# Padding small products and rewriting the order strings in a transformer tower on one Trainium2 core

## The chip, the cores and the metric

The kernel runs on one core of a Trainium2 chip. The metric is the device time of one execution in microseconds (us). Below, PE is TensorE, DVE VectorE, ACT ScalarE and POOL GpSimd. The kernel before was timed three times: 5163.71, 5164.55 and 5167.16 us, median 5164.55.

## The reference

Thirty-two images of 256x256 become 257 tokens of 256 channels each. Two transformer layers follow. Every layer keeps its input (`h = h + f(layernorm(h))`).

```python
h = haar_tokens(x)                       # 3 Haar levels, softmax-weighted details, merged back
h = concat([cls_tok, h], axis=1)         # T = 257 tokens of 256 channels

def attn0(x):                            # 16 heads of 64, 4 key/value groups
    q, k, v = rmsnorm(x @ wq.T), rmsnorm(x @ wk.T), x @ wv.T
    s = q @ k.T / 8 + slope[head] * (key - query)   # causal, window of 128
    return (softmax(s) @ v) @ wo.T

def ffn0(x):                             # one scale for each token, rounded to fp8
    s = max(amax(abs(x), -1), 1e-12) / 448
    return (fp8(x / s) * s) @ (w * wscale).T + b

def attn1(x):                            # 16 heads of 16, no mask
    q, k = rope(layernorm(x @ wq)), rope(layernorm(x @ wk))
    return (softmax(q @ k.T / 4) @ v) @ wp.T + b

def ffn1(x):                             # a shared gated unit and top-2 of 8 experts
    out = silu(x @ sw1.T) * (x @ sw3.T) @ sw2.T
    return out.at[flat_idx].add(routed(x))          # flat_idx < 8: the first rows alone
```

## The kernel before, in words

Channels lie on the 128 partitions (two blocks of 128), tokens along the free axis. Where tokens must lie on partitions they are cut into tiles of 86, 86 and 85 rows. The sixteen heads of a layer are worked off one or two at a time through eight PSUM banks.

The work on an image is cut into six parts of fixed numbers of steps (`STRETCHES`, L104): `token` (Haar levels, their weights), `first` (norm 0, q/k/v projections of layer 0, rough scores), `att0` (scores, softmax, context, output of layer 0), `middle` (norm 1, fp8 product, norm 2, q/k/v of layer 1, rotary part, rough scores), `att1` (attention of layer 1) and `last` (norm 3, the gated unit). All engines walk through the same two strings, `ORDER_0` and `ORDER_1` (L106 and L108): each letter lets one part go one step further (`weave`, L122). `ORDER_0` mixes att0 of image i (letter a), middle of i-1 (m), last of i-2 (l) and token of i+1 (t). `ORDER_1` mixes att1 of i-1 (b) and first of i+1 (f). A round is one pass through both strings. The strings alone set the order on every engine; within it an engine waits on semaphores that the others count up.

Rough scores are a bfloat16 pass of queries by keys ahead of the exact scores: only each query's maximum is taken from them, and it is subtracted ahead of the exponential. In layer 0 they are products of one tile of keys with 64 rows, head 2j on partitions 0 to 63 and head 2j+1 on 64 to 127 (tile `qkb`; maxima on DVE, L1504, into `mtok`). In layer 1 DVE writes keys masked for a pair of heads (`rough_keys`, L1594), PE multiplies two blocks of 128 queries of each head by them, and DVE takes the maximum (L1609).

The layer norms get 1/sqrt on DVE as a chain of eleven small instructions (`root`, L1426 to L1431), from variances that PE has summed into one column a tile; PE then spreads the result to 128 partitions ("wide": three products by `ident` on `small`), and DVE multiplies by it (L1447). The same chain serves the q/k norms: in layer 1, roots for groups of heads are turned (`root1` by `ident`) and spread by four products by `expand` before the rotary products by `rotate`. Each chain waits until the next count of one semaphore shared by all roots.

Names used below: `smalla` and `smallb` (root tiles of norms 0 and 3, and of norms 1 and 2), `qks` (roots of the q/k norm of layer 0), `rec` (the token image, turned on PE at L728 and copied into `h` by ACT at L1187), `vx` (values), `sumsel` (gathers sums of probabilities), `pick` with `posk`/`posq` (position bias and shift), `u` (work tile of the rotary part; before it, the absolute maxima), `sq` and `fs` (work tiles of the fp8 rounding, L1537 to L1550), `xna`, `xnb` (normalized inputs), `lg` (gate scores). In layer 1 the token number 256 is one over two blocks of 128 and is treated apart (`vlast`, `qlast`, `klast`, `pklast`: the last row).

## Time and profile before

| | before |
|---|---|
| median of three runs | 5164.55 us |
| the profiled execution | 5130.8 us |
| its span | 5129.0 us |
| mean granted clock of TensorE | 0.917 |
| PE busy | 4511.7 us (88%), 34597 products |
| DVE busy | 2565.6 us (50%) |
| ACT busy | 1589.8 us (31%) |
| POOL busy | 756.4 us (15%) |
| the chain that ended last, by engine | PE 70%, DVE 17%, issue 6%, ACT 6% |

Busy time of PE includes what it spends at half clock, so a busy PE is not a fast one; the granted clock is given apart. "Idle" and "wait" are PE standing still for the named instruction of another engine. A window is a stretch of the span, in us from its start. The loop of 29 rounds runs from 394.75 to 4685.43.

### The profile page before, as it was taken

Reading aid. Unit: us, or ns where it says so; the run is one execution under the profiler, and the core shown is the slowest. Engines: PE = TensorE matmul, PEld = TensorE weight load, DVE = VectorE, ACT = ScalarE, POOL = GpSimd, SP = SyncE. Lnnn points to the kernel's source line nnn. Section 1 sums busy time; section 2 is a strip of 40 time slices with the busy share of each in tenths; the row PEclk is TensorE's granted clock in tenths of the full one; section 3 lists DMA queues with packets and bytes.
Section 4 is the critical chain, followed back from the end, with each engine's and each line's share of the span. In section 5 each row is a group of like instructions: output and inputs, shape, how many; then the busy total and the mean of one; then the engine's idle time right before and its main releaser. Section 6 shows DMA issues by size and latency. Waiting matters only on the chain.

```text
span 5129.0 us, 94519 instructions
## 1 busy us (share of the span) xinstructions
PE 4511.7 (88%) x34597; PEld 3038.4 (59%) x34597; DVE 2565.6 (50%) x7614; ACT 1589.8 (31%) x3425; POOL 756.4 (15%) x1764
## 2 busy tenths in 40 slices
PE   4799999999999999999999999999999999999737
PEld 2556666666556666666666666566666656665425
DVE  3355545545554554455545545555554455555342
ACT  1233332333333223333332333333223333332101
POOL 2111111101111111111111101111111111110000
PEclk8799999999999999999999999999999999999766
DMA  1000000000000000000000000000000000000000
GB/s 65 3 3 5 5 5 5 5 3 5 3 5 5 5 5 3 5 3 5 5 5 5 5 3 5 3 5 5 5 5 3 5 3 5 3 3 3 3 29 1
DMA packets 19319, 33.04 MB, mean 6 GB/s; under 512 B 3306, under 2 KB 12912, under 8 KB 18336
## 3 DMA queue, kind: packets, MB, share of 16 engines
q1 hardware_dynamic: 10528, 19.19, 1.2%
q10 hardware_dynamic: 8448, 8.42, 0.6%
q8 instruction: 320, 5.24, 0.4%
q14 instruction: 23, 0.19, 0.0%
HBM read 19.11 MB, written 8.50 MB: 5 GB/s over the span
## 4 chain that ended last, share of the span: by engine, by line
PE 70%; DVE 17%; issue 6%; ACT 6%; ACTq 1%; DMA 0%; SPq 0%; DVEq 0%; POOL 0%; POOLq 0%
PE PS L681 69%; DVE t_mtok L1504 3%; DVE t_mtok L1609 3%; ACT t_h L1187 1%; ACT t_att L1228 1%; DVE t_cena L1439 1%; ACT t_qk L1198 1%; DVE t_u L1575 1%; PE PS L728 1%; ACT t_qk L1199 1%; DVE t_qk L1496 1%; DVE t_smalla L1427 1%; ACT t_att L1294 1%; DVE t_y L1514 1%; DVE t_rsum L1520 1%
## 5 line engine op out<-in xcount | busy, mean ns | idle before, releaser
L1228 ACT ACTIVATE t_att<-PS 86x470 f32<-86x470 f32 x512 | 280.4, 554 | 441.0 <-PE PS L681 440.3
L681 PE MATMUL PS<-t_qr,t_km 64*128 64x256 f32 x2048 | 333.3, 417 | 24.0 <-ACT t_att L1294 22.3
L1504 DVE TENSOR_REDUCE t_mtok<-PS 86x2 f32<-86x172 f32 (+2 forms) x768 | 309.3, 465 | 80.8 <-PE PS L681 80.8
L1609 DVE TENSOR_REDUCE t_mtok<-PS 128x2 f32<-128x512 f32 x512 | 327.6, 684 | 25.9 <-PE PS L681 23.9
L613 POOL TENSOR_TENSOR t_sq<-t_sq 128x258 f32<-128x258 f32 x256 | 173.2, 677 | 1087.5 <-ACT t_sq L1200 1080.2
L1294 ACT ACTIVATE t_att<-PS 128x1024 f32<-128x1024 f32 x256 | 261.6, 1022 | 200.4 <-PE PS L681 199.7
L681 PE MATMUL PS<-t_att,t_vx 86*64 86x214 f32 (+2 forms) x3072 | 304.8, 340 | 1.9 <-ACT t_att L1228 1.9
L681 PEld LDWEIGHTS PS<-t_qk 64*86 64x86 f32 x3072 | 236.3, 165 | 114.0 <-issue 93.4
L681 PE MATMUL PS<-t_qkb 64*128 64x256 bf16 (+3 forms) x2560 | 243.0, 261 | 66.5 <-DVE t_mtok L1609 58.7
L681 PE MATMUL PS<-t_y,t_wo 128*128 128x257 f32 x1024 | 295.8, 412 | 0.0
L681 PE MATMUL PS<-t_qk 64*86 64x214 f32 (+2 forms) x3072 | 295.0, 329 | 0.0
L681 PEld LDWEIGHTS PS<-t_att,t_vx 86*64 86x64 f32 x3072 | 222.1, 154 | 99.7 <-issue 54.3
L1426 DVE TENSOR_SCALAR t_qks<-PS 86x6 f32<-86x6 f32 x32 | 5.1, 160 | 548.9 <-PE PS L681 548.9
L671 POOL PARTITION_ALL_REDUCE t_u<-t_xnb x32 | 63.3, 1979 | 1330.8 <-DVE t_xnb L1447 1330.8
L681 PEld LDWEIGHTS PS<-t_qkb 64*86 64x86 bf16 (+2 forms) x2560 | 92.7, 108 | 271.4 <-issue 190.5
L681 PE MATMUL PS<-t_xna,t_wq 128*128 128x257 f32 x1024 | 243.8, 392 | 1.6 <-DVE t_xna L1447 1.6
L627 POOL TENSOR_SCALAR t_rec<-t_avg,t_w 128x8 f32<-128x8 f32 x32 | 10.3, 321 | 1522.4 <-DVE t_w L1481 1522.4
L681 PEld LDWEIGHTS PS<-t_qr,t_km 64*128 64x128 f32 x2048 | 160.8, 192 | 105.9 <-ACT t_att L1294 43.3
L681 PEld LDWEIGHTS PS<-t_xna,t_wq 128*128 128x128 f32 x1024 | 192.6, 193 | 47.8 <-issue 19.5
L681 PE MATMUL PS<-t_h,t_ones 128*128 128x257 f32 x512 | 139.6, 405 | 91.3 <-DVE t_h L1654 44.8
L681 PEld LDWEIGHTS PS<-t_y,t_wo 128*128 128x128 f32 x1024 | 178.0, 193 | 62.6 <-issue 27.7
L1273 ACT ACTIVATE t_shift<-PS 16x256 bf16<-16x256 f32 x64 | 23.9, 373 | 609.4 <-PE PS L681 608.6
(305 smaller groups left out, 8939.2 us busy)
## 6 DMA issues: line engine op xcount, KB each, us to landing
t_img<-in_x SPq DMA_DIRECT2D x32, 256.0 KB, 2.6
out_tokens<-t_osb ACTq DMA_DIRECT2D x32, 172.0 KB
out_tokens<-t_osb ACTq DMA_DIRECT2D x32, 85.0 KB
t_wq<-in_wq SPq DMA_DIRECT2D x1, 1024.0 KB
t_wo<-in_wo SPq DMA_DIRECT2D x1, 1024.0 KB
t_wq<-in_ew SPq DMA_DIRECT2D x1, 1024.0 KB, 6.9
t_wo<-in_ew SPq DMA_DIRECT2D x1, 1024.0 KB, 9.0
t_ew<-in_ew SPq DMA_DIRECT2D x1, 1024.0 KB, 12.1
```

The lines of the kernel that those rows point to most:

```text
L613: add = G.tensor_tensor(into, into, sq[:, n, :], op=ALU.add)
L671: pool.partition_all_reduce(amax, n1.xn[:, :, :], P, ABSMAX).then_inc(absmax_done.sem, 1)
L681: return pe.matmul(o, l, r, start=start, stop=stop, skip_group_check=loose)
L728: m = pe.transpose(PS[0:64, 5 + r // 4, (r % 4) * P:(r % 4 + 1) * P], rec[:, 168 + 64 * r:168 + 64 * (r + 1)], ident[:, :])
L1187: cp = A(dst, src, ACT.Copy)
L1198: A(qk[0:64, 8 + g, 0:T], src, ACT.Copy)
L1199: A(qk[64:P, 8 + g, 0:T], src, ACT.Copy)
L1228: A(pr0[:, h % 6, :], PS[0:TT, h % 2, 0:W0], ACT.Exp).then_inc(probs0.sem, 1)
L1294: A(pr1[:, 2 * n % 8:2 * n % 8 + 2, :, :], PS[:, 0:2, :].rearrange("p b (t n) -> p b t n", t=2), ACT.Exp).then_inc(probs1.sem, 1)
L1427: ch.step(V.tensor_scalar(y.bitcast(I32), v.bitcast(I32), -0.5, 1597463007.0, ALU.mult, ALU.add))
L1504: m = V.tensor_reduce(mtok[0:TT, t, 2 * j:2 * j + 2], PS[0:TT, b:b + 2, kc:kc + kn], axis=AX_X, op=ALU.max)
L1609: V.tensor_reduce(mtok1[:, :, h:h + 1], PS[:, 4 + h % 2, :].rearrange("p (t n) -> p t n", t=2), axis=AX_X, op=ALU.max).then_inc(rowmax1.se ...
```

## The change

Seven things are changed; the arithmetic stays the same but for terms that are zero.

1. **Order.** Both order strings are rewritten; the numbers of steps are unchanged.
2. **Small products at full size.** `collect`, `spread`, `mtok`, `vlast`, `pklast`, `qlast`, `klast` and the bfloat16 identity get rows or columns of zeros, so that the products that use them have 128 rows or fill 128 columns. `expand` goes from 32 to 96 rows, its other operand `root96` is written by DVE as a product with a mask, in place of a copy. The product of `vlast` becomes four, one a head.
3. **Rough scores of layer 0 on 128 rows.** The keys lie twice in `qkb`, once with zeros in the upper and once in the lower 64 partitions (two copies by ACT where there was one).
4. **Rough scores of layer 1 on 128 rows.** Keys are masked for one head each, by 16 copies of ACT in a ring of four, in place of eight on DVE for pairs.
5. **Transposes.** `rec` is turned by four transposes of 128 columns in place of eight of 64; ACT copies the result out in eight pieces in place of four.
6. **Root signals.** Each root chain waits for its own semaphore.
7. **Tables.** The wider tables are loaded once: `collect` and `spread` 256 KB each in place of 32, `expand` 192 in place of 64, and `tilemask` 99 KB.

Instruction by instruction the new strings do this at the three places that matter below. The first is PE at the start of a round, around the wide products of norm 3 (`ident` by `smalla`); `qk` are exact scores of layer 0, `att` by `vx` the context product. Before:

```order
L681 MATMUL PS<-t_qk 86x85 x2
L681 MATMUL PS<-t_ident,t_smalla 128x86 x2
L681 MATMUL PS<-t_ident,t_smalla 128x85
L819 ISA
L681 MATMUL PS<-t_att,t_vx 64x214 x2
L681 MATMUL PS<-t_att,t_vx 64x171 x2
L681 MATMUL PS<-t_att,t_vx 64x85 x2
L681 MATMUL PS<-t_att,t_sumsel 32x214 x4
L681 MATMUL PS<-t_att,t_sumsel 32x171 x4
L681 MATMUL PS<-t_att,t_sumsel 32x85 x4
```

and now:

```order
L685 MATMUL PS<-t_qk 86x85 x2
L822 ISA
L685 MATMUL PS<-t_att,t_vx 64x214 x2
L685 MATMUL PS<-t_att,t_vx 64x171 x2
L685 MATMUL PS<-t_att,t_vx 64x85 x2
L685 MATMUL PS<-t_att,t_sumsel 32x214 x4
L685 MATMUL PS<-t_att,t_sumsel 32x171 x4
L685 MATMUL PS<-t_att,t_sumsel 32x85 x4
L685 MATMUL PS<-t_ident,t_smalla 128x86 x2
L685 MATMUL PS<-t_ident,t_smalla 128x85
```

The wide products have moved behind six context products and twelve sums. The second place is PE in the middle of the round, where the roots of layer 1 (`root`) are turned and expanded, `dots` are the logits of the next image's tokens, and the rotary products (`u` by `rotate`) begin. Before:

```order
L681 MATMUL PS<-t_qk 86x85 x2
L681 MATMUL PS<-t_root,t_expand 128x257
L819 REGISTER_ALU
L681 MATMUL PS<-t_att,t_vx 64x214 x2
L681 MATMUL PS<-t_att,t_vx 64x171 x2
L681 MATMUL PS<-t_att,t_vx 64x85 x2
L681 MATMUL PS<-t_root,t_expand 128x257
L717 REGISTER_ALU
L681 MATMUL PS<-t_dots,t_ones 128x10
L681 MATMUL PS<-t_root,t_expand 128x257 x2
L681 MATMUL PS<-t_u,t_rotate 128x257 x3
```

and now:

```order
L721 REGISTER_ALU
L685 MATMUL PS<-t_dots,t_ones 128x10
L813 REGISTER_ALU
L685 MATMUL PS<-t_posk,t_pick 86x470 x2
L685 MATMUL PS<-t_root,t_expand 128x257 x4
L685 MATMUL PS<-t_u,t_rotate 128x257
L685 MATMUL PS<-t_qk 86x214 x2
L685 MATMUL PS<-t_qk 86x171 x2
L685 MATMUL PS<-t_qk 86x85 x2
L685 MATMUL PS<-t_u,t_rotate 128x257 x2
```

The four expand products stand in one row behind the picks of a head, the logits ahead of them, and the scores and the context of that head have moved behind them. The third place is DVE early in the round, behind the root chain of norm 3. Before:

```order
L1431 SCALAR_TENSOR_TENSOR t_smalla<-t_smalla 86x3
L1447 TENSOR_TENSOR t_xna<-t_cena,PS 128x514
L1537 TENSOR_TENSOR t_sq<-t_u 128x257
L84 REGISTER_ALU
L1538 TENSOR_SCALAR t_sq<-t_sq 128x257
L84 REGISTER_ALU
L1539 TENSOR_SCALAR t_sq<-t_sq,t_w8s 128x257
L1540 RECIPROCAL t_sq<-t_sq 128x257
```

and now:

```order
L1457 SCALAR_TENSOR_TENSOR t_smalla<-t_smalla 86x3
L1564 TENSOR_TENSOR t_sq<-t_u 128x257
L84 REGISTER_ALU
L1565 TENSOR_SCALAR t_sq<-t_sq 128x257
L84 REGISTER_ALU
L1566 TENSOR_SCALAR t_sq<-t_sq,t_w8s 128x257
L1567 RECIPROCAL t_sq<-t_sq 128x257
L84 REGISTER_ALU
L1474 TENSOR_TENSOR t_xna<-t_cena,PS 128x514
```

The input of the gates (`xna`) is now written behind the scale and the reciprocal of the fp8 rounding. In `ORDER_1` two copies of ACT change places: the first of Q to bfloat16 now stands ahead of the last exponential of layer 1, and the two of K stand ahead of the one before it; and PE's exact scores and context of layer 1 lie further apart between the projections. The last wait of `ORDER_0`, for the exponentials of the last row, now stands behind the last output product of layer 0 and the last scores.

```diff
-ORDER_0 = ("mlmlamaaammlammalalaamamllmalaamllmlmlmmaaalaltttmaammttmamtat"
+ORDER_0 = ("mmlamamaalmlmaaaalmamlaamlmllaamllmamalmallmalmatammtattmtmmta"
-ORDER_1 = ("ffbbbfbfbbfbfbbbbfbbbbbfffbbbffffbfffffffbbfbbbbbbfbbbfffbbffb"
+ORDER_1 = ("ffbbfbbfbbffbbbbbfbbbbfffbffffffffbbfffbbbbfbbbbfbfbbbffbbbfbf"
...
-        collect = table("collect", [P, 4, H])
-        spread = table("spread", [H, 4, P])
+        collect = table("collect", [P, 4, P])
+        spread = table("spread", [P, 4, P])
-        expand = table("expand", [32, 4, P])
+        expand = table("expand", [96, 4, P])
+        tilemask = table("tilemask", [96, T])
+        identw = sb("identw", [P, P], BF16)
-        qkb = sb("qkb", [P, 12, T], BF16)
+        qkb = sb("qkb", [P, 16, T], BF16)
-        mtok = sb("mtok", [TT, 3, H])
+        mtok = sb("mtok", [TT, 3, P])
-        root32 = sb("root32", [32, T])
+        root96 = sb("root96", [96, T])
-        vlast = sb("vlast", [H, H, 32])
+        vlast = sb("vlast", [P, H, 32])
-        pklast = sb("pklast", [H, T])
+        pklast = sb("pklast", [P, T])
...
@@ TensorE, first @@
-                for r in range(8):
-                    m = pe.transpose(PS[0:64, 5 + r // 4, (r % 4) * P:(r % 4 + 1) * P],
-                                     rec[:, 168 + 64 * r:168 + 64 * (r + 1)], ident[:, :])
+                for r in range(4):
+                    m = pe.transpose(PS[:, 5, r * P:(r + 1) * P], rec[:, 168 + P * r:168 + P * (r + 1)], ident[:, :])
...
                         for r in range(2):
-                            m = mm(PS[0:tn, ROUGH[j % 2] + r, kc:kc + kn], qkb[64 * r:64 * r + 64, j, t0:t0 + tn],
-                                   qkb[64 * r:64 * r + 64, 8 + j // 2, k0:k0 + kn], False, t == 2)
+                            m = mm(PS[0:tn, ROUGH[j % 2] + r, kc:kc + kn], qkb[:, j, t0:t0 + tn],
+                                   qkb[:, 8 + 4 * r + j // 2, k0:k0 + kn], False, t == 2)
...
-                    m = mm(PS[96:96 + H, 4, t0:t0 + tn], mtok[0:tn, t, :], ident[0:tn, 0:tn])
+                    m = mm(PS[:, 4, t0:t0 + tn], mtok[0:tn, t, :], ident[0:tn, 0:tn])
@@ TensorE, middle @@
-                    m = mm(PS[0:32, 4, t0:t0 + tn], root1[:, 0, t, :], ident[0:TT, 0:tn])
+                    m = mm(PS[0:96, 4, t0:t0 + tn], root1[:, 0, :, :].rearrange("p t n -> p (t n)"), ident[0:TT, 0:tn])
-                    mm(PS[:, 4 + n % 2, 0:T], expand[:, n, :], root32[:, :]).then_inc(qk1_wide.sem, 1)
+                    mm(PS[:, 4 + n % 2, 0:T], expand[:, n, :], root96[:, :]).then_inc(qk1_wide.sem, 1)
-                    m = mm(PS[0:H, 4, 0:T], qlast[:, c, :], qr[:, 2 + c, :], c == 0, c == C - 1)
+                    m = mm(PS[:, 4, 0:T], qlast[:, c, :], qr[:, 2 + c, :], c == 0, c == C - 1)
...
-                    pe.wait_ge(kmb_ready.sem, kmb_ready.at(i, h // 2 + 1))
-                    rows = slice(64 * (h % 2), 64 * (h % 2) + 64)
+                    pe.wait_ge(kmb_ready.sem, kmb_ready.at(i, h + 1))
                     for t in range(2):
-                        m = mm(PS[:, 4 + h % 2, 256 * t:256 * t + 256], q1b[rows, h // 8, t * P:(t + 1) * P],
-                               kmb[rows, h // 2 % 4, :])
+                        m = mm(PS[:, 4 + h % 2, 256 * t:256 * t + 256], q1b[:, h // 8, t * P:(t + 1) * P],
+                               kmb[:, h % 4, :])
@@ TensorE, att1 @@
-                    mm(PS[:, 2 + g % 2, 0:T], vlast[:, 4 * g:4 * g + 4, :], pklast[:, :], False, True,
-                       loose=True).then_inc(pv1.sem, 1)
+                    for h in heads:
+                        k = 32 * (h % 4)
+                        m = mm(PS[k:k + 32, 2 + g % 2, 0:T], vlast[:, h, :], pklast[:, :], False, True, loose=True)
+                    m.then_inc(pv1.sem, 1)
...
-                    mm(PS[:, n % 2, 0:T], spread[:, n, :], rz[:, :]).then_inc(rz_wide.sem, 1)
+                    mm(PS[:, n % 2, 0:T], spread[:, n, :], rsum[:, :]).then_inc(rz_wide.sem, 1)
@@ ScalarE, first @@
-                    cp = A(dst, src, ACT.Copy)
+                    for odd in range(2):
+                        src = PS[64 * odd:64 * odd + 64, 5, :].rearrange("p (r q n) -> p r q n", r=4, q=4)[:, :, cg, :]
...
+                        cp = A(dst, src, ACT.Copy)
...
-                A(qkb[:, 8:12, :], qk[:, 8:12, 0:T], ACT.Copy).then_inc(qk0_bf16.sem, 1)
+                for r0, n in ((0, 8), (64, 12)):
+                    A(qkb[r0:r0 + 64, n:n + 4, :], qk[r0:r0 + 64, 8:12, 0:T], ACT.Copy).then_inc(qk0_bf16.sem, 1)
@@ ScalarE, middle @@
+                def rough_keys(h):
+                    if h >= 4:
+                        act.wait_ge(rowmax1.sem, rowmax1.at(i, h - 3))
+                    A(kmb[:, h % 4, :], qr[:, 2 + h // 8, 0:256], ACT.Copy, scale=headmask[:, h // 8, h:h + 1])\
+                        .then_inc(kmb_ready.sem, 1)
...
@@ VectorE @@
-            def root(ch, y, v, w, x, sums, eps, done):
-
-                wait_next(dve, n_due, roots_due)
+            def root(ch, i, y, v, w, x, sums, eps, due, done):
+
+                dve.wait_ge(due.sem, due.at(i, 1))
...
-                V.tensor_copy(root32[:, :], PS[0:32, 4, 0:T]).then_inc(root1_copied.sem, 1)
+                V.tensor_tensor(root96[:, :], tilemask[:, :], PS[0:96, 4, 0:T], op=ALU.mult).then_inc(root1_copied.sem, 1)
...
-                def rough_keys(n):
-                    V.tensor_scalar(kmb[:, n % 4, :], qr[:, 2 + n // 4, 0:256], pairmask[:, n % 4:n % 4 + 1], None,
-                                    ALU.mult).then_inc(kmb_ready.sem, 1)
-
-                rough_keys(0)
-                rough_keys(1)
...
-                    if h % 2 == 0 and h + 4 < H:
-                        rough_keys(h // 2 + 2)
```

## Rows read from the trace of the kernel before

In a row of windows stand: the stretch, its length, busy us of PE, PE's weight loads, DVE, ACT and POOL (each with its instructions), the granted clock of PE (1.00 is full), the DMA share and GB/s. Of the two stretches of 3.40 us at half clock in the long round one is shown; the other is 2401.00 to 2404.40.

**Rows 1.** Windows: one short round, one long round, all 29 rounds.

```profile
2020.14:2166.80 146.66, 134.21 (x1053) 90.64 (x1053) 76.85 (x233) 48.65 (x106) 23.64 (x55) 0.95 0.02 5
2313.52:2463.92 150.40, 138.90 (x1053) 92.45 (x1053) 76.90 (x233) 48.76 (x106) 23.55 (x55) 0.92 0.02 5
394.75:4685.43 4290.68, 3941.02 (x30538) 2650.12 (x30538) 2228.55 (x6723) 1412.78 (x3074) 680.21 (x1577) 0.94 0.02 5
```

**Rows 2.** Waits of PE in the loop: us in total, times, longest.

```profile
PE PS L681 <- DVE t_mtok L1609: 52.6, 60, 1.1
PE PS L681 <- DVE t_smalla L1431: 44.3, 29, 1.6
PE PS L681 <- DVE t_h L1654: 42.0, 29, 1.6
PE PS L681 <- ACT t_h L1187: 37.6, 29, 1.3
PE PS L681 <- DVE t_qks L1431: 31.8, 29, 1.1
PE PS L728 <- DVE t_h L1526: 31.5, 29, 1.1
PE PS L681 <- ACT t_sq L1200: 30.5, 58, 0.7
```

**Rows 3.** Windows of the short round: around both half-clock stretches, and the rough scores.

```profile
2035.40:2042.60 7.20, 6.59 (x45) 4.27 (x45) 4.04 (x20) 3.16 (x8) 0.62 (x2) 1.00 0.01 2
2042.60:2046.00 3.40, 3.40 (x13) 1.85 (x14) 3.30 (x10) 0.37 (x1) 2.94 (x11) 0.50 0.00 0
2125.50:2131.40 5.90, 4.38 (x21) 3.15 (x20) 2.13 (x4) 0.47 (x1) 0.00 (x0) 1.00 0.01 3
2138.20:2141.60 3.40, 1.88 (x19) 1.58 (x18) 2.22 (x10) 0.56 (x1) 1.58 (x1) 0.99 0.00 0
2141.60:2151.80 10.20, 10.20 (x68) 7.41 (x68) 5.67 (x12) 1.72 (x5) 0.00 (x0) 0.50 0.01 2
```

**Rows 4.** Windows of the long round at half clock.

```profile
2336.10:2342.90 6.80, 6.80 (x45) 3.42 (x43) 5.16 (x13) 1.15 (x3) 5.87 (x20) 0.50 0.00 0
2353.20:2356.60 3.40, 3.40 (x11) 1.97 (x11) 1.76 (x5) 0.00 (x0) 0.00 (x1) 0.50 0.00 0
```

**Rows 5.** Timeline of PE in the short round: start, us, instruction [idle before <- releaser].

```profile
2039.49 0.70 PE L681 MATMUL PS<-t_root,t_expand 32*128 32x257 f32 x2
2040.50 0.69 PE L681 MATMUL PS<-t_root,t_expand 32*128 32x257 f32 x2 [0.31 <-DVE t_z L1471]
2140.79 0.91 PE L681 MATMUL PS<-t_ident,t_smalla 86*128 86x86 f32 x6 [1.52 <-DVE t_smalla L1431]
2110.77 0.41 PE L681 MATMUL PS<-t_qkb 64*86 64x86 bf16 x6
2111.10 0.64 PE L681 MATMUL PS<-t_att,t_v1x 128*32 128x256 f32 x8
2052.33 0.40 PE L681 MATMUL PS<-t_qkb 64*128 64x256 bf16 x4
```

**Rows 6.** Groups of instructions: count | busy, mean ns | idle before, releaser.

```profile
L1594 DVE TENSOR_SCALAR t_qkb<-t_qr,t_pairmask 128x256 bf16<-128x256 f32 x256 | 94.1, 378 | 0.0
L1209 ACT ACTIVATE t_qkb<-t_qk 128x1028 bf16<-128x1028 f32 x32 | 34.0, 1061 | 118.5 <-DVE t_qk L1496 118.5
L1540 DVE RECIPROCAL t_sq<-t_sq 128x257 f32<-128x257 f32 x32 | 56.2, 1757 | 0.0
L1187 ACT ACTIVATE t_h<-PS 64x256 f32<-64x256 f32 x128 | 79.5, 621 | 114.0 <-PE PS L728 112.9
L1294 ACT ACTIVATE t_att<-PS 128x1024 f32<-128x1024 f32 x256 | 261.6, 1022 | 200.4 <-PE PS L681 199.7
L1609 DVE TENSOR_REDUCE t_mtok<-PS 128x2 f32<-128x512 f32 x512 | 327.6, 684 | 25.9 <-PE PS L681 23.9
```

**Rows 7.** Window in the load phase, when nothing else runs.

```profile
10.00:20.00 10.00, 0.00 (x0) 0.00 (x0) 0.00 (x0) 0.00 (x0) 0.00 (x0) 1.00 1.05 348
```

More of the change, by code:

```diff
@@ L1267, in middle @@
                 A(q1b[:, :, :], qr[:, 0:2, :], ACT.Copy).then_inc(q1b_ready.sem, 1)
+                def rough_keys(h):
[3 more added lines that the diff above has]
+                        .then_inc(kmb_ready.sem, 1)
                 yield
+                for h in range(4):
+                    rough_keys(h)
                 yield
-                yield from idle(8)
+                for h in range(4, H + 4):
+                    if h < H:
+                        rough_keys(h)
+                    if h % 2:
+                        yield
                 act.wait_ge(max1_turned.sem, max1_turned.at(i, 1))
@@ L1275, in middle @@
                 act.wait_ge(last_scores.sem, last_scores.at(i, 1))
-                A(pklast[:, :], PS[0:H, 5, 0:T], ACT.Exp).then_inc(last_probs.sem, 1)
+                A(pklast[0:H, :], PS[0:H, 5, 0:T], ACT.Exp).then_inc(last_probs.sem, 1)
                 A(pqlast[:, :, :], PS[:, 4, 0:2 * H].rearrange("p (t h) -> p t h", t=2), ACT.Exp)\
@@ L1363, in _ @@
             setup(V.memset(vx[:, :, :, :], 0.0))
+            setup(V.memset(mtok[:, :, :], 0.0))
+            setup(V.memset(mtok1[:, :, :], 0.0))
+            setup(V.memset(qlast[:, :, :], 0.0))
+            setup(V.memset(klast[:, :, :], 0.0))
+            setup(V.memset(identw[:, :], 0.0))
+            setup(V.memset(rsum[:, :], 0.0))
             setup(V.memset(v1x[:, :, :, :], 1.0))
+            setup(V.memset(vlast[:, :, :], 0.0))
+            setup(V.memset(pklast[:, :], 0.0))
             setup(V.memset(shift1[:, :], 0.0))
             setup(V.memset(qk[:, :, T:TP], 0.0))
+            setup(V.memset(qkb[:, 8:16, :], 0.0))
             setup(V.memset(sq[:, :, T:TP], 0.0))
@@ L1443, in layernorm @@
                 yield
-                root(ch, *[nm.small[:, k, :] for k in range(4)], PS[0:TT, nm.var_bank, 0:3], 1e-5, nm.root_done)
+                root(ch, i, *[nm.small[:, k, :] for k in range(4)], PS[0:TT, nm.var_bank, 0:3], 1e-5, nm.var_done,
+                     nm.root_done)
                 yield
@@ L1490, in first @@
                 yield from idle(13)
-                root(ch, *[qks[:, k, :] for k in range(4)], PS[0:TT, 7, 0:6], 1e-6, qk0_root)
+                root(ch, i, *[qks[:, k, :] for k in range(4)], PS[0:TT, 7, 0:6], 1e-6, qk0_sums, qk0_root)
                 ch.end()
@@ L1818, in tables @@
     own = hd[None, None, :] == 4 * np.arange(4)[None, :, None] + k[:, None, None] // 32
-    t["collect"] = (own & (k[:, None, None] % 32 == 16)).astype(np.float32)
+    t["collect"] = np.zeros((P, 4, P), np.float32)
+    t["collect"][:, :, 0:H] = own & (k[:, None, None] % 32 == 16)
     tile_head = 8 * np.arange(4)[None, :, None] + k[None, None, :] // 16
-    t["expand"] = (np.arange(32)[:, None, None] == tile_head).astype(np.float32)
-    t["spread"] = own.transpose(2, 1, 0).astype(np.float32)
+    t["expand"] = (np.arange(96)[:, None, None] % 32 == tile_head).astype(np.float32)
+    t["tilemask"] = (np.arange(96)[:, None] // 32 == np.arange(T)[None, :] // TT).astype(np.float32)
+    t["spread"] = np.zeros((P, 4, P), np.float32)
+    t["spread"][0:H] = own.transpose(2, 1, 0)
     rot = np.zeros((P, P), np.float32)
```

66 lines of the change are left out of this document (33 added, 33 removed).

## The prediction, made before the changed kernel was run

> **What bounds the kernel now.** I read the page first: PE is busy 88% of the span and no other engine half of it, and the chain that ended last is 70% PE. So the end is set by PE: by its products, by its waits, and by its clock. The windows come next [rows 1]: 29 rounds take 4290.68 us, 147.95 each, 84% of the span. A short round takes 146.66, of which PE is busy 134.21, so it waits 12.45; a long one takes 150.40 at a lower granted clock, with the same 1053 products. By their length 19 rounds are short and 10 long. Third, what PE waits for [rows 2]: the seven rows sum to 270.3 us, 9.3 a round, each a fixed place (29 or twice 29 times).
>
> Fourth, the clock. In the short round it is at 0.50 (1.2 GHz of 2.4) twice. Drop A, 10.20 us from 2141.60, comes right behind a stretch in which PE worked 1.88 of 3.40 us; drop B, 3.40 us from 2042.60, behind one in which it worked 6.59 of 7.20 [rows 3]. What ran there [rows 5]: ahead of A one-column variance products, a 1.52 us wait for `smalla` and the wide products behind it; ahead of B the expand products of 32 rows and the ten-column logits. Against that, 2125.50 to 2131.40 with 4.38 of 5.90 busy on products of 128 rows stays at 1.00. The long round is at half clock for 6.80 and twice 3.40 us ahead of its own A [rows 4], which I take as long as the short round's, so 10.2 us more than the short one; it is 3.74 us longer [rows 1]. So half clock costs 0.37 us for each of its us; where PE never waits in it, as in A and B (busy 10.20 of 10.20, 3.40 of 3.40), up to 0.50.
>
> **The change part by part**, in us a round, negative is gain.
>
> *Wide products of norm 3 behind a context and twelve sums (first place of the order).* The context and sums ran right behind the wide ones, 2.7 us of work even in drop A; ahead of them they fill the 1.52 us wait: −1.5. With the stretch ahead filled, A should go; its 10.20 us of unbroken work would take half: −5.1 (bounds: 0 if the clock still falls, −5.1). What is late next: DVE writes `xna` behind the fp8 scale and its reciprocal, 1.76 us [rows 6] and three small ones (about 1.1 by the same width at 0.38 each, the nearest row being the 0.378 of L1594). These 2.9 us stood behind `xna` before. The gates and the gated unit wait for `xna`, and the fp8 product for what follows it; scores of a head lie between. I put 1.6 as exposed (bounds 0, since the score step may cover it, and 2.9). Step: −5.0.
>
> *Expand on 96 rows, in one row with the picks ahead (second place).* Products have the same columns, so the same 0.69 to 0.70 for two passes [rows 5]; I take no price for 96 rows (bounds −0.2 and +0.3 for four). B's half clock is gone: −1.7 (bounds 0, −1.7). The 0.31 wait for `z` goes, 9.1 us in all being a third of a us a round; a wait for the logits' DVE steps may come: together −0.3. The mask product of DVE replaces a copy of the same 257 columns: 0. Step: −2.0.
>
> *The three more drops of long rounds.* They lie in the stretches that the same edits fill. 10 of 29 rounds by 3.74: −1.3 (bounds 0, −1.3).
>
> *Rough scores of layer 1.* DVE loses eight key products, 8 by 0.378 = 3.0 [rows 6]; it is what PE waits for here (L1609: 52.6 in all, 1.8 a round) since each maximum takes 0.684, sixteen 10.9. ACT takes sixteen copies of half a microsecond or so; it is busy 48.65 of 146.66, and its exponentials of layer 0 stand between. PE's products of 64 rows ran two heads side by side (0.40 for four, [rows 5]); on 128 rows they can't: +0.8 (bounds 0, and +3.2 if each of 16 heads took 0.2 more, all beside no wait). The L1609 wait falls by the keys, 3.0 at most, but `wo` products that filled it are partly moved: −1.2. The wait for `h` at L1654, 42.0 in all, 1.4 a round, ends the string; behind it now the last scores and the exponentials of the last row are the last to come: −0.3. Step: −0.7 (bounds −3, +2.5).
>
> *Transposes and `rec`.* Four for eight: −0.5 by half of eight short products with their loads. ACT copies: four of 0.621 = 2.5 [rows 6] become eight; each has half the elements, and I take 0.37 (fixed part as in the other short rows, between 0.31, half, and 0.62, none saved): 3.0, +0.5, at a place where PE waits 1.3 for them (L1187: 37.6 in all). The wait for L1526 (31.5) ahead of the transposes stays. Step: −0.1 (bounds −0.5, +2.5).
>
> *The order of `first`.* Exact scores of layer 1 no longer stand between projections 2 and 3, and a score stands between the square sums and the q/k norm: waits of 30.5 (L1200) and 31.8 (`qks`), 2.1 a round, go: −2.1 (bounds 0, −2.1). Two ACT copies of K for one: the cost of one is 1.06 [rows 6], and a copy on 64 partitions of the same length costs the same, so +1.06; they and Q's copy stand ahead of exponentials of 1.02 [rows 6], for which PE's next scores wait: +1.1. Queued behind them on ACT are these exponentials alone. Rough scores of layer 0: six products took 0.41 and what follows begins 0.33 after they began, pairs side by side [rows 5]; each of eight pairs in a row costs up to 0.2 more: +1.6 (bounds 0, +3.2). The wide turn of `mtok` +0.3; the last row's values in four products on their own columns against one: −0.3, and I let 0.3 of the rough scores' cost lie beside DVE's maxima. Step: +0.3 (bounds −3, +4).
>
> *Root signals.* A chain no longer waits for the count of an unrelated one. No row names such a wait apart: 0.
>
> Sum: −5.0 −2.0 −1.3 −0.7 −0.1 +0.3 = −8.8. The order is new everywhere, and waits open where I can't read them; in rounds where each edit worked one short drop of 3.4 us may be left, at 0.37 to 0.50 its 1.3 to 1.7. Allowance +1.3. So −7.5 a round, 140.4 where 147.95 stood, and −218 in 29.
>
> Outside the loop lie 838 us of the span: one whole round and some incomplete ones. I take two rounds' worth, −15. Loads: 224+224+128+99 = 675 KB more, at 348 GB/s [rows 7] 2.0 us, and some fills on DVE: +3. Sum −230: 5130.8 becomes 4901. The median of the runs is 1.0066 times the profiled time (5164.55 by 5130.8); −230 by that is −232, and so **4933**.
>
> A page bears on what moves the clock. Drop B shows a half clock behind 6.59 of 7.20 us busy. The Trainium skill, "TensorE: Matmul & The Clock Gate", section "Part 1: The HAM clock gate (the "warmup" mystery)", says the gate is set by how busy the PE has been recently; by that alone A would go and B, in a busy stretch, would stay. The trace agrees at A and speaks against it at B. It makes a rival of its own below.
>
> **The rivals.**
>
> *All drops go.* The allowance is not needed: −8.8 by 29 is −255, with −12 outside −267, by 1.0066 −269: 4896. For it: every drop of [rows 3, 4] that I looked at follows a stretch that the change fills or widens. Against: new waits.
>
> *The clock follows busy time alone, and zero rows change nothing.* A goes, by its filled wait; B (1.7) and the long rounds' drops (1.3) stay: −5.8 a round, −168−12, by 1.0066 −181: 4983. For it: A. Against: B's 6.59 of 7.20, and the 4.38 of 5.90 that kept full clock.
>
> *The clock does not move at all.* Only waits go: −8.8 less the clock's −8.1, and no 1.6 exposed where the clock is slow, −2.3 a round; −67−5, 5092. For it: products with more rows cost and give no work, and nothing in the trace shows that they count.
>
> *Slower: new waits draw the clock down.* The long K copies ahead of the exponential make PE stand 1.8 us before a score of layer 1; `xna` behind the reciprocal makes it stand 1 to 1.6 ahead of the gates. At A, 1.52 of waiting came with 10.20 us at half clock, 5.1 lost. One such drop leaves 3.7 of the 8.8; from the second on the sum is above zero: −8.8+10.2 = +1.4, by 29 +41, +3 for the loads: 5164.55+44+2 = 5211 with two in the rounds outside. For it: A's size. Against: the waits that go are 3.6 a round and lie next to the drops.
>
> **How the numbers follow.** Forecast 4933: 0.40. All drops gone, 4896: 0.25. Busy time alone, 4983: 0.10. Clock unmoved, 5092: 0.14. Slower, 5211: 0.11. A measurement tells 0.2%, 10 us, from no change. The range: below 4896 the exposed 1.6 and K's 1.1 may be covered, −2.7 by 29 half of the time −39: 4860 at the lower end; at the upper it takes in the case of the unmoved clock with some of its cost, 5110, and leaves out the slower one and its neighbourhood. The likeliest one's own range is 4890 to 4975. Faster by over 0.2%: all but the last case, less 0.03 from the edge of the unmoved clock: 0.86; within: 0.03; slower: 0.11.
>
> **What would show it.** Mean clock of the loop 0.97 or more where 0.94 stood; no wait for `smalla` over 0.3; the windows with expand at 1.00 and no half clock in the 10 us behind the wide products of norm 3; rounds of about 140 and of one length. The fp8 step: a new wait of PE for `xna` or the fp8 rounding of about 1 to 2 us a round. The K copies: a wait for the exponential of layer 1 of about 1.8. Rough scores: their products take longer, and the wait for the maxima of L1609 is below 1.0 a round. Wrong I would be by half clock at new places, by rough scores that cost over 3 us each layer, or by a PE busy time that has not fallen under 130 us a round.

## The result and the profile after

The changed kernel takes 4821.14 us (median of four runs, 4819.40 to 4821.33) against 5164.13 before: a ratio of 0.9334, 95% interval 0.9318 to 0.9350. It is faster by 343 us where 231 were forecast; 4821 lies below the range of 4860 to 5110. In later measurements the kernel before read 5143 to 5156 and the changed one 4824.8, a ratio of 0.9383 (0.9364 to 0.9403); the variants below are compared by their medians with 4821 to 4825, and each has its ratio.

| | before | after |
|---|---|---|
| span of the profiled execution | 5129.0 | 4819.5 |
| mean granted clock | 0.917 | 0.942 |
| PE busy, products | 4511.7, 34597 | 4251.7, 35237 |
| DVE / ACT busy | 2565.6 / 1589.8 | 2507.6 / 1882.3 |
| chain by engine | PE 70%, DVE 17% | PE 73%, DVE 13% |

The windows of the changed kernel, in the columns of [rows 1]: first the same 29 rounds (28 of the loop and the whole one behind it), then three rounds by themselves.

```profile
374.36:4386.66 4012.30, 3708.49 (x31117) 2755.90 (x31117) 2170.91 (x6485) 1677.25 (x3683) 678.36 (x1577) 0.97 0.02 5
1635.88:1771.74 135.86, 125.28 (x1075) 93.54 (x1074) 74.82 (x224) 57.85 (x127) 23.76 (x55) 0.99 0.02 5
2051.20:2188.71 137.51, 126.98 (x1075) 94.55 (x1074) 75.00 (x224) 57.82 (x127) 23.51 (x55) 0.98 0.02 5
1912.19:2051.20 139.01, 128.43 (x1075) 95.32 (x1073) 74.91 (x224) 57.84 (x127) 23.48 (x55) 0.96 0.02 5
```

A round takes 138.36 where it took 147.95: -9.59. Adding up the trace's stretches at 0.50, half clock fell from 17.30 us a round to 8.94. PE never waits in them, so work at full clock is busy time less half of that: 3941.02/29 - 8.65 = 127.24 before, 3708.49/29 - 4.47 = 123.41 now. The rest of a round is waiting: 12.06 before, 10.47 now. So the 9.59 are 4.18 of clock, 1.59 of waits and **3.83 of work that PE no longer does**, though it has 20 products more a round (35237 against 34597 in 32 images). The last is what the forecast did not have. Work, here and below, is what is left of PE's busy time when every stretch of half clock is counted at half its length.

The waits of PE in the same window (us in all, times, longest):

```profile
PE PS L685 <- ACT t_att L1313: 64.0, 30, 2.2
PE PS L685 <- ACT t_h L1192: 59.1, 29, 2.0
PE PS L685 <- DVE t_h L1673: 44.7, 28, 1.7
PE PS L685 <- ACT t_att L1234: 26.9, 58, 2.4
PE PS L685 <- DVE t_xna L1474: 26.2, 29, 1.0
PE PS L685 <- DVE t_mtok L1628: 24.4, 58, 0.6
PE PS L732 <- ACT t_pqlast L1296: 24.2, 29, 0.8
```

Against [rows 2], the waits for `smalla`, `qks` and the square sums (44.3, 31.8, 30.5) are gone, that for the maxima of layer 1 went from 52.6 to 24.4, and the transposes wait for the last row (`pqlast`, 24.2) where they waited for `h` (31.5). Four have grown or are new: the exponential of layer 1 behind the two copies of K (12.7 before), the eight copies of the token image (37.6 before), the exponential of layer 0 (L1234; 14.5 before), and `xna` behind the reciprocal.

Two places of the timeline show the work. First the changed kernel in layer 0's rough scores: the start of a row to the start of the next is what a step costs.

```profile
2127.04 0.56 PE L685 MATMUL PS<-t_posq,t_pick 128*86 128x471 bf16 x2
2127.43 0.58 PE L685 MATMUL PS<-t_qkb 128*86 128x86 bf16 x6
2127.85 0.56 PE L685 MATMUL PS<-t_posq,t_pick 128*86 128x471 bf16 x2
```

Picks and rough scores of two heads take 0.39 + 0.42 = 0.81. The same picks and products before, from the same view of the short round:

```profile
2109.38 0.59 PE L681 MATMUL PS<-t_posq,t_pick 128*86 128x471 bf16 x2
2109.91 0.40 PE L681 MATMUL PS<-t_qkb 64*86 64x86 bf16 x6
2110.24 0.59 PE L681 MATMUL PS<-t_posq,t_pick 128*86 128x471 bf16 x2
```

They took 0.53 + 0.33 = 0.86. The rough scores are dearer by what side by side had saved, and the picks, whose code is untouched, are cheaper by more. Next comes where the half clock now is, first in the round of 139.01, then in that of 137.51:

```profile
1944.20:1948.10 3.90, 1.86 (x16) 1.19 (x12) 0.00 (x0) 3.79 (x9) 0.00 (x0) 1.00 0.00 0
1948.10:1958.40 10.30, 10.30 (x80) 6.14 (x78) 3.01 (x14) 3.06 (x5) 0.00 (x0) 0.51 0.01 2
2118.90:2122.30 3.40, 3.40 (x20) 2.01 (x17) 0.44 (x2) 2.40 (x4) 0.00 (x0) 0.50 0.00 0
2156.30:2159.80 3.50, 3.50 (x11) 2.29 (x10) 2.80 (x7) 1.10 (x3) 0.00 (x0) 0.52 0.00 0
```

The first drop (1948.10) is as long as A, behind a stretch in which PE waited 2.04 of 3.90 us for the eight image copies of ACT, the place of a wait that the change made longer. The next round waits there just as long and keeps the full clock; it has two short drops instead, one 0.7 us behind the end of the 2.20 us wait for the exponential behind K, one 1 us behind the end of the 0.90 us wait for `xna`. The two kinds of round take turns through most of the loop.

### The profile page after: what moved, and what is told of

It reads as the page before. It is cut to its first block, busy times and chain, and to the rows that moved or that the text cites. A ratio compares the mean times of both kernels' runs of the same rounds, so it can differ in the third digit from the quotient of the medians.

```text
span 4819.5 us, 95845 instructions
## 1 busy us (share of the span) xinstructions
PE 4251.7 (88%) x35237; PEld 3152.0 (65%) x35237; DVE 2507.6 (52%) x7368; ACT 1882.3 (39%) x4097; POOL 754.6 (16%) x1764
## 4 chain that ended last, share of the span: by engine, by line
PE 73%; DVE 13%; issue 6%; ACT 6%; ACTq 1%; SPq 0%; DMA 0%; POOL 0%; DVEq 0%; POOLq 0%
PE PS L685 73%; ACT t_h L1192 2%; DVE t_mtok L1531 2%; DVE t_sq L1567 1%; ACT t_att L1234 1%; DVE t_mtok L1628 1%; DVE t_rsum L1547 1%; DVE t_qk L1523 1%; ACT t_att L1313 1%; DVE t_smalla L1453 1%; DVE t_xna L1474 0%; ACT t_qkb L1215 0%; DVE t_h L1673 0%; PE PS L732 0%; SPq L511 0%
## 5 line engine op out<-in xcount | busy, mean ns | idle before, releaser
L685 PE MATMUL PS<-t_qr,t_km 64*128 64x256 f32 x2048 | 362.1, 446 | 76.4 <-ACT t_att L1313 75.0
L1234 ACT ACTIVATE t_att<-PS 86x470 f32<-86x470 f32 x512 | 280.8, 555 | 293.2 <-PE PS L685 290.0
L685 PE MATMUL PS<-t_qkb 128*128 128x256 bf16 (+3 forms) x2560 | 322.8, 256 | 27.3 <-DVE t_mtok L1628 27.3
L1278 ACT ACTIVATE t_qkb<-t_qr,t_headmask 128x256 bf16<-128x256 f32 x512 | 249.9, 507 | 197.5 <-DVE t_mtok L1628 180.3
L685 PEld LDWEIGHTS PS<-t_qkb 128*86 128x86 bf16 (+2 forms) x2560 | 224.0, 116 | 137.7 <-issue 26.3
L685 PEld LDWEIGHTS PS<-t_qk 64*86 64x86 f32 x3072 | 215.5, 151 | 105.8 <-issue 93.2
L685 PE MATMUL PS<-t_att,t_vx 86*64 86x214 f32 (+2 forms) x3072 | 261.7, 305 | 12.4 <-ACT t_att L1234 12.4
L685 PE MATMUL PS<-t_qk 64*86 64x214 f32 (+2 forms) x3072 | 267.0, 306 | 0.5 <-DVE t_z L1498 0.5
L685 PE MATMUL PS<-t_y,t_wo 128*128 128x257 f32 x1024 | 265.9, 382 | 0.0
L685 PEld LDWEIGHTS PS<-t_att,t_vx 86*64 86x64 f32 x3072 | 196.9, 136 | 90.7 <-issue 35.4
L685 PEld LDWEIGHTS PS<-t_h,t_ones 128*128 128x128 f32 x512 | 91.2, 193 | 164.4 <-ACT t_h L1192 80.0
```

The costliest lines, as they stand in the source:

```text
L685: return pe.matmul(o, l, r, start=start, stop=stop, skip_group_check=loose)
L1234: A(pr0[:, h % 6, :], PS[0:TT, h % 2, 0:W0], ACT.Exp).then_inc(probs0.sem, 1)
L1278: A(kmb[:, h % 4, :], qr[:, 2 + h // 8, 0:256], ACT.Copy, scale=headmask[:, h // 8, h:h + 1])\
```

## The experiments

In the kernel the price reads about 0.09 us: from its start to the next, a pick of 471 columns took 0.292 (median) ahead of a 64-row product before and takes 0.199 ahead of one of 128 rows now. R: the clock falls behind stretches of products with few rows as well as behind waits. Against them N: no such price, and B: busy time alone moves the clock.

The figures by the round of the variants are means over 28 rounds, between the same two points of each trace. There the changed kernel has 123.42 us of work, 10.52 of waits and 8.78 of half clock a round.

**By itself** (`modes`): seven stretches of products with no waits.

```diff
+ for name, kinds, count in STRETCHES:
+     for n in range(70): mm(n, full, 128, 128)
+     for n in range(count): mm(n, tiles[name], *kinds[n % len(kinds)])
```

> No part of the computation: it writes zeros, and TensorE runs products of 257 float32 columns with no waits between them. Seven stretches, each behind 70 products of 128 rows: 100 of 64 rows, 100 of 16 rows, 128 and 64 rows in turn, 128 and 16 rows in turn, 100 of 16 result columns, 128 and 16 result columns in turn, 200 of 64 rows in the lower and upper half in turn. Theory M: a product alone of its kind takes 0.43 us in every uniform stretch whatever its rows, one in a stretch of two kinds in turn 0.43 + 0.09 = 0.52 (100 of them 52 us against 43), and the halves in turn 0.22. Rival N: 0.43 in turn too. Theory R: the clock falls in the stretch of 16 rows, though the engine never rests, and not in that of 16 result columns only if columns of the result don't count; rival B (busy time alone): full clock throughout.

Timeline (start, us, products; each of 257 float32 columns stands as two):

```profile
85.07 30.60 PE L52 MATMUL PS<-t_full,t_w 128*128 128x257 f32 x140
41.54 43.60 PE L52 MATMUL PS<-t_half,t_w 64*128 64x257 f32 x200
115.60 81.83 PE L52 MATMUL PS<-t_few,t_w 16*128 16x257 f32 x200
230.00 62.88 PE L52 MATMUL PS<-t_alt,t_w 128*128 128x257 f32 x200
323.25 111.10 PE L52 MATMUL PS<-t_alt,t_w 128*128 128x257 f32 x200
466.32 43.51 PE L52 MATMUL PS<-t_cols,t_w 128*16 128x257 f32 x200
540.20 58.35 PE L52 MATMUL PS<-t_altcols,t_w 128*128 128x257 f32 x200
629.01 43.60 PE L52 MATMUL PS<-t_pairs,t_w 64*128 64x257 f32 x400
```

and windows (here without a column for ACT) of the stretches of 64 rows, of 16 rows once the clock has fallen, of 128 and 64 rows in turn, of 128 and 16 rows in turn, and of 16 result columns:

```profile
42.00:85.00 43.00, 43.00 (x200) 36.89 (x198) 0.00 (x0) 0.00 (x0) 1.00 0.00 1
124.00:197.00 73.00, 73.00 (x172) 56.27 (x170) 0.00 (x0) 0.00 (x0) 0.50 0.00 0
231.00:292.80 61.80, 61.80 (x198) 28.99 (x196) 0.00 (x0) 0.00 (x0) 1.00 0.00 1
323.50:434.00 110.50, 110.50 (x200) 48.04 (x198) 0.00 (x0) 0.00 (x0) 0.52 0.00 0
466.50:509.70 43.20, 43.20 (x200) 19.21 (x198) 0.00 (x0) 0.00 (x0) 1.00 0.00 0
```

A product among its own kind takes 0.436 with 128 rows and with 64 (30.60/70, 43.60/100). With 128 and 64 rows in turn it takes 0.629, with 128 and 16 result columns in turn 0.584: 0.19 and 0.15 more for each change, at full clock. M stands and N falls; I had expected 0.09, half of it. Each float32 product is two passes, and the starts of the single passes show where the 0.19 lies: with 128 and 64 rows in turn the last pass ahead of a change takes 0.307 to 0.310 from its start to the next, where it takes 0.217 in a uniform stretch, and the first pass behind a change takes 0.321. So some 0.09 lies at the change, the 0.09 of the kernel's picks, which are one pass each, and another 0.10 inside the float32 product behind it. (Ahead of the second pass of 16 result columns it is 0.227, so there the second part is all but missing.) In the kernel before, the first of two such passes on 128 rows and columns takes 0.321 behind a change and 0.216 elsewhere (medians): the kernel pays both parts. Side by side is real too: 200 halves in 43.60. And the stretch of 16 rows falls to half clock with PE busy 73.00 of 73.00, and so does the one of 128 and 16 rows in turn (0.52, busy 110.50 of 110.50), where 64 rows and 16 result columns keep 1.00: R stands for rows, and B falls. All of `modes` is one execution. The Trainium skill, "TensorEngine Tiling (Array Packing)", section "Key Properties", says that changing the tiling mode drains the TensorE; by that rule the trace agrees.

**One padding undone at a time**, the new order and all else kept. Rough scores of layer 0 back on 64 rows (the planes of K hold each head where it was, so only the slices change):

```diff
-  qkb[:, j, t0:t0 + tn], qkb[:, 8 + 4 * r + j // 2, k0:k0 + kn]
+  qkb[64 * r:64 * r + 64, j, t0:t0 + tn], qkb[64 * r:64 * r + 64, 8 + 4 * r + j // 2, k0:k0 + kn]
```

> The changed kernel (4821.1 us), but the rough score products of layer 0 run on 64 rows again, heads side by side; ScalarE's two copies of K, the order and all else stay. Theory M (PE pays about 0.09 us each time two products in a row differ in their number of rows or columns by class: 128, 64, up to 32): 15 more changes a round cost 15 x 0.093 = 1.4 us, side by side gives back 1.6 us, so PE's own work changes by -0.2 a round and the time stays at 4815 plus or minus 12, with the picks ahead (posq by pick) dearer again by 0.9 us a round. Rival N (no such price): 1.6 us a round less, 31 rounds, 4772. On top of either, if products with few rows count less for the clock (theory R), half clock grows by one or two short drops a round: up to +1.5 a round, 4860.

Measured: 4822.55 us (0.9369, 0.9352 to 0.9386), the same as the changed kernel. The timeline:

```profile
2140.24 0.41 PE L685 MATMUL PS<-t_qkb 64*86 64x86 bf16 x6
2140.58 0.60 PE L685 MATMUL PS<-t_posq,t_pick 128*86 128x471 bf16 x2
2141.10 0.40 PE L685 MATMUL PS<-t_qkb 64*86 64x86 bf16 x6
```

The picks are back at 0.52, the scores at 0.34, together the 0.86 of before. Work is 123.33 a round against 123.41, with 69 changes against 54. M holds to 0.1 us a round; N's 4772 is 50 away.

Rough scores of layer 1 on the 64 rows of their head:

```diff
-  q1b[:, h // 8, t * P:(t + 1) * P], kmb[:, h % 4, :]
+  q1b[rows, h // 8, t * P:(t + 1) * P], kmb[rows, h % 4, :]     # rows = 64 * (h % 2) and on
```

> The changed kernel, but the rough score products of layer 1 run on the 64 rows that hold their head; keys still come from ScalarE for one head each. Theory M: 14 more changes a round cost 1.3 us, side by side gives back 0.8: +0.5 a round, 4836. Rival N: -0.8 a round, 4796. Theory R adds up to 1.5 a round of clock.

Measured: 4787.07 (0.9307, 0.9288 to 0.9326): faster, where M said slower. M's own term is there: work 124.21, +0.80, with `wo` and the sums' products dearer by 1.36 and the scores cheaper by 0.77. The clock outweighs it: 3.53 us of half clock a round in place of 8.78, one short drop in every round, and all rounds of 136.5. The drops lie elsewhere in these rounds, of another length; I couldn't have read that ahead.

Roots on 32 partitions, expanded by 32 rows (so their turn, too, has 32 result columns in place of 96):

```diff
-  m = mm(PS[0:96, 4, t0:t0 + tn], root1[...96 columns...], ident[0:TT, 0:tn])
+  m = mm(PS[0:32, 4, t0:t0 + tn], root1[:, 0, t, :], ident[0:TT, 0:tn])
-  expand[:, n, :], root96[:, :]
+  expand[0:32, n, :], root96[0:32, :]
```

> The changed kernel, but the roots of layer 1 are turned onto 32 partitions, copied by VectorE without the mask, and expanded by products of 32 rows. Theory M: 2 more changes a round, +0.2 us, 4827. Theory R (rows count for the clock): the half clock behind the expand products that was seen before comes back, 3.4 us or more a round, +1.3 to +1.7, 4865 to 4880. Rival B (busy time alone moves the clock): no more half clock than the 8.9 us a round of the changed kernel, 4827.

Measured: 4873.76 (0.9467, 0.9449 to 0.9485). Work 123.32, no dearer; half clock 12.80 a round. Windows of one round, ahead of and in the drop:

```profile
1372.00:1380.20 8.20, 8.06 (x91) 6.03 (x90) 5.63 (x24) 2.28 (x6) 0.00 (x0) 1.00 0.01 2
1380.20:1387.10 6.90, 6.90 (x24) 4.12 (x25) 3.90 (x15) 2.40 (x6) 3.85 (x15) 0.51 0.00 0
```

Drop B is back in 18 of 29 rounds, from 2 to 4 us behind the logits, with PE busy 8.06 of 8.20 us ahead of it; the changed kernel has no drop there in any. R stands in the kernel itself: the 96 rows against 32 (and 96 columns in the turn of the roots) are what took B away, and `modes` has rows, not result columns, bring the clock down.

The other small products back at 16 rows or columns:

```diff
-  spread[:, n, :], rsum[:, :]
+  spread[0:H, n, :], rsum[0:H, :]
-  collect[:, g, :], mtok[0:tn, t, :], mtok1[:, t, :], qlast[:, c, :], klast[:, c, :], identw[:, :]
-  and the last token's values, broadcast to 128 columns
+  the same, 16 columns each; vlast[0:H, 4 * g:4 * g + 4, :], pklast[0:H, :] in one product
```

> The changed kernel, but the products by spread and by the last row's values have 16 rows again, and those that gather sums (collect), the last row's scores and the turned maxima fill 16 columns. Theory M: 17 more changes a round cost 1.6 us, 4870. Rival N: nothing, 4821. Theory R would add half clock in the stretch of the spread and output products; rival B none.

Measured: 4912.84 (0.9545, 0.9529 to 0.9562). Work 124.81 with 73 changes, +1.40 where M had 1.6; half clock 12.92, +4.1. M stands; M alone gave 4870, and the rest is half clock. That this is R is not shown: I had put it in the stretch of the spread and output products, and no drop lies there. The drop behind the image copies has become longer instead, up to 17.1 us, and of what ran in it only the last row's values had their rows changed (one product of 16 rows for four of 128).

```profile
1986.70:2003.70 17.00, 17.00 (x96) 11.39 (x97) 4.23 (x17) 4.75 (x7) 0.00 (x0) 0.50 0.00 1
```

**Order and padding apart.** The changed kernel with both old strings, with the old `ORDER_1` alone, and the new strings with all four paddings undone. Each edit is the strings or the sum of the edits above; ScalarE's copies, the transposes and the root signals stay changed in all of them:

```diff
- ORDER_0, ORDER_1 = the new strings
+ ORDER_0, ORDER_1 = those of the kernel before      (old_order; order1_old: ORDER_1 alone)
```

> The changed kernel with the two order strings of the kernel before; all padding, copies and signals stay. Theory M and R: the gain of the products (3.8 us of work a round) and of VectorE's lost keys (about 1) stays, the waits that the new strings fill come back with the long half clock behind the wait for smalla; only the half clock behind the expand products stays away. About 148.0 - 3.8 - 1.0 - 1.5 = 141.7 a round, 4965. Rival (the order is the whole gain): 5150 or more.

> The changed kernel with the new string for the first half of the round (att0, middle, last, token) and the old one for the second (att1, first). Theory: the waits for the square sums and the roots of the q/k norm (2.1 us a round in the kernel before) return in part, those of the first half stay filled: +1.5 to +2.5 a round, ratio 0.943 to 0.950. Rival (the first string alone keeps the clock up, the second does nothing): 0.933.

> The changed kernel with its new strings, but every padded product back at its small size (rough scores of both layers on 64 rows, expand on 32, spread and the last row on 16, collect and the turned maxima on 16 columns); ScalarE's copies, the transposes and the signals stay. If the four undone parts add up as their single runs did (0.0035 - 0.0027 + 0.0133 + 0.0211 in the ratio to the kernel before): 0.969, 5003. Theory M gives 46 more changes, +4.3, less 2.4 of side by side: +2.0 a round of work, and R some 8 us more of half clock, +3.5. Rival (order is the whole gain): 4821.

Measured: `old_order` 5127.97 (0.9965, 0.9948 to 0.9982), `order1_old` 4892.20 (0.9516, 0.9495 to 0.9536), `order_only` 4968.57 (0.9668, 0.9642 to 0.9695). The paddings on the old order give 0.35% alone: my 4965 was wrong by 163. Work does fall (124.10 a round), but waits rise to 15.39 and half clock stays at 16.82. Its waits:

```profile
PE PS L685 <- ACT t_h L1192: 54.8, 28, 2.0
PE PS L685 <- DVE t_mtok L1628: 47.3, 112, 0.6
PE PS L685 <- ACT t_att L1313: 47.0, 35, 2.2
PE PS L685 <- DVE t_smalla L1457: 42.7, 28, 1.6
PE PS L685 <- DVE t_klast L1617: 26.1, 28, 0.9
```

The old fixed waits are all there, and the copies that the paddings need are added to them. The new strings without the paddings give 3.3%: work 125.31, waits 10.31, half clock 14.02. (The four single runs added up to 5003; 4969 came out.)

This run also divides the 3.83 us of lost work. It has 102 changes of class, as good as the 103 of before, and 1.93 us less work; the four paddings then take 48 changes and 1.89 us more away, side by side paid for. So half of the lost work is theory M's. Of the other half 0.40 lies in the transposes and 0.54 in layer 1's rough products, which take 3.11 from start to start in place of 3.65 in the same shapes; the rest is spread thin, and no run shows why.

In the product 0.9965 x 0.9668 = 0.963 the two would give 3.7%, and together they give 6.2 to 6.7%: the strings make room for the copies, and only with both does half clock come down to 8.9. The old `ORDER_1` costs 1.9 us a round, all of it waits (12.45 against 10.52; 0.4 more work and 0.4 less clock cancel), 1.05 for the square sums and 1.02 for `qks`: the forecast of 1.5 to 2.5 held, its ratio of 0.943 to 0.950 just missed.

**What still waits.** ScalarE's second copy of K behind the exponential:

```diff
-  both copies of K, then the exponential
+  A(qkb[0:64, 8:12, :], qk[0:64, 8:12, 0:T], ACT.Copy); yield; ...
+  A(qkb[64:128, 12:16, :], qk[64:128, 8:12, 0:T], ACT.Copy)   # ahead of the copy of Q
```

> The changed kernel, but ScalarE's second copy of K stands behind the exponential of layer 1, not ahead of it. Theory: TensorE's wait of 2.2 us a round for that exponential falls by the copy's 1.06, and the copy of Q that it now precedes is not yet waited for: -1.1 a round, 4788. Rival: the rough scores then wait for Q, and nothing is won: 4821. The moments of half clock may shift by a short drop either way.

Measured: 4767.25 (0.9279, 0.9254 to 0.9304). The longest wait goes from 2.2 to 1.0 as said, but 0.73 a round comes back as a wait for the copy of Q, ahead of the rough scores' picks: there the rival was right, and waits fall by only 0.2 in all. What makes it 54 us is the clock: half clock 4.27 a round, and in 10 of 29 rounds there is none.

Four of the image copies on DVE, ahead of its keys for the exact scores, and then behind them:

```diff
+  dve.wait_ge(rec_turned.sem, rec_turned.at(i, 1))      # in step 1 of first, then in step 2
+  for cg in range(4): V.tensor_copy(dst, PS[64:P, 5, ...])    # then rec_half; ScalarE keeps PS[0:64, 5, ...]
+  pe.wait_ge(rec_half.sem, rec_half.at(i, 1))
```

> As ksplit (0.9279), and VectorE does the four copies of the token image that come from the upper partitions, beside ScalarE's four. Theory: TensorE's wait of 2.04 us a round for them is the length of ScalarE's eight copies (3.2 us); with four beside four it falls by 1.2 to 1.6: ratio 0.918 to 0.921. Rival (VectorE's keys for the exact scores, now behind its copies, are waited for instead): 0.928. A short drop of the clock more or less a round moves either by 0.008.

> As recdve_ksplit, but VectorE's four copies stand behind its three keys for the exact scores of layer 1, not ahead of them. Theory: in recdve_ksplit TensorE's wait for the image copies (2.0 us a round) only changed into one for those keys (2.2); with the keys first both are short, -1.0 to -1.6 a round against ksplit: 4720 to 4740 where ksplit took 4767 and the changed kernel 4825. Rival: what follows (exponentials of layer 1) is late all the same and the wait moves on to them: 4767.

Measured: 4774.45 (0.9288, 0.9264 to 0.9312), no gain on `ksplit`, and 4670.15 (0.9056, 0.9032 to 0.9081). The first, in the waits:

```profile
PE PS L686 <- DVE t_km L1664: 58.2, 28, 2.1
PE PS L686 <- DVE t_h L1683: 44.1, 28, 1.7
```

The wait for the image (57.0) is gone and one of 58.2 for the keys stands in its place, just behind: the rival was right. With the keys first the one for the keys is gone and 0.5 a round is left of that for the image. One round of it:

```profile
1458.90:1591.50 132.60, 123.74 (x1074) 92.81 (x1073) 76.46 (x228) 56.06 (x123) 23.44 (x55) 1.00 0.02 5
```

Waits fell by 1.5 us a round against `ksplit`, as forecast, and half clock from 4.27 to 1.10: two rounds of three have none. The clock was not in that forecast, and so it missed by 50 us (4720 to 4740). It beats the changed kernel by 3.2% (4670.15 against 4824.8).

Last, layer 1's rough scores on 64 rows in both of these:

> As recdve_ksplit, with the rough scores of layer 1 on 64 rows. By theory M +0.8 us a round of TensorE work (14 more changes of rows, less the side by side), so 0.005 slower than recdve_ksplit; that rough1_64 alone was faster lay in its clock (3.5 us of half clock a round against 8.8), which depends on where in the round a drop falls and needn't repeat. If the rows of layer 1 bought the clock for good (rival), it is 0.010 faster than recdve_ksplit.

> As recdve2_ksplit, with the rough scores of layer 1 on 64 rows: +0.8 us a round of TensorE work by theory M, 0.005 slower, unless the clock (rounds of another length) falls less often.

Measured: 4766.38 (0.9275, 0.9253 to 0.9297) beside 4774.45, and 4688.88 (0.9093, 0.9071 to 0.9115) beside 4670.15. Work is dearer by 0.6 us a round both times. In the first, half clock is 3.41 against 5.49 and hides it, so that the two are level within the noise, neither the 0.5% slower of the theory nor the 1% faster of the rival; in the second it is 1.83 against 1.10 and doesn't. So the gain of `rough1_64` doesn't carry over: it lay in its clock, and is no property of 64 rows.

> The changed kernel itself, as the common measure of this chip: 0.9334 of the kernel before, and half clock of some 8.8 us a round.

Measured: 4824.80, half clock 8.65 a round.

## Why the prediction was wrong

By its own terms the forecast of -7.5 a round was -6.8 of clock, -2.6 of waits and +1.9 of work. Measured: -4.2, -1.6 and -3.8. So work was 5.7 better than forecast, clock and waits together 3.6 worse, and the sum is 2.1 off: 60 us in 29 rounds. That it came so near is luck. Outside them the span fell by 31 where I had 12, and the factor 1.0066 from profile to median, which holds for the kernel before, added 32 that the changed kernel doesn't have: its profile and its runs agree within 2 us.

- **The step that failed is the price of the small products.** I costed full size at nothing or as a loss (rough scores +0.8 and +1.6, expand 0, spread and collect not at all). The loss by itself was right: the rough products cost 1.0 and 0.8 more. What I left out is that every change of shape class holds PE up. 49 fewer changes by the kernel's 0.09 are 4.4. By `order_only` the four paddings bring 1.9 us of work a round, where I had them cost 2.4. They are not the whole of the error: another 1.9 of lost work, of which I had 0.5 by the transposes, came at the same number of changes, and for the remaining 1.5 the cause is open. The row was there: `expand` of 32 rows is listed at 0.69 to 0.70 for two passes [rows 5], and I read it as the price of 257 columns. Two passes of the same length on 128 rows, among 128-row products, are listed lower, here in the timeline of the changed kernel:

```profile
2133.07 0.60 PE L685 MATMUL PS<-t_rsum,t_spread 128*128 128x257 f32 x2
```

- **Clock: right direction, too much.** A went with the wait for `smalla`: `old_order`, with every padding, has both back (42.7 us of wait in 28 rounds, 10.2 us or more of half clock at A's place in 27 of 29 rounds). B went through the rows, as forecast; `expand_32` and `modes` show that rows do it and not busy time. But new drops came behind the new waits for the image copies, the exponential behind K and `xna`. It is the mechanism of the slower rival at under half of its price: 8.94 us of half clock a round cost 4.5, where that rival put 10.2. The allowance had only 1.3 for it. The Trainium skill, "TensorE: Matmul & The Clock Gate", section "Part 1: The HAM clock gate (the "warmup" mystery)", says that the gate goes by how busy PE has been recently. That fits A; 73.00 us of unbroken busy time at 0.50 in `modes` speak against it as the whole rule, and the measurement decides.
- **Wide products of norm 3:** wait 1.52 to 0, as said. The new wait for `xna` is 0.90, not 1.6, inside its bounds. Context and sums were read too long: they took 3.50 us in drop A (from 2141.62 to 2145.12), 1.9 at full clock and not 2.7, enough to fill the wait all the same.
- **Rough scores of layer 1:** the wait for the maxima fell by 0.97 (said 1.2). That for `h` at the end of the string didn't fall: 1.45 to 1.54.
- **Transposes:** work -0.40 (said -0.5), but eight copies take 3.23 us, 0.40 each, and the wait grew by 0.74, not 0.5. The terms as written add up to 0.0, not to the step's -0.1, 3 us in all. The wait ahead of them, which was to stay, is 0.25 shorter.
- **The order of `first`:** the 2.1 went, and the exponential behind K is waited for 2.21 (said 1.8); it had 0.44 before, so the cost is 1.8 where the sum had 1.1. `order1_old` and `ksplit` show both by themselves.
- **Signs:** no wait for `smalla`, the loop's clock at 0.97, expand at full clock in every round of the loop and the wait behind K came true. Rounds of one length did not: they range from 135.9 to 140.5. Nor did a full clock behind the wide products of norm 3: in 15 of 29 rounds a short drop begins some 4 us behind them (from 2152.13 to 2156.3 above). And half clock at new places, a sign of being wrong, is there.

What stays open: the part of the lost work that came without fewer changes; why the same wait draws a drop in one round and none in the next, and how that hangs together with the round's length, which was only observed; and what ScalarE's keys for layer 1, the transposes and the root signals are worth by themselves, since no run undoes them.
